# A two-layer attention and mixture network on one core: the A_up rows of the mixture fetched for all four choices at once, staged, and moved by DMA

## The diff under test

The tables' halves stay as they are in value, but A_up's columns are regrouped by output row, so that one matmul of 128 stationary columns (four output rows n of each of four blocks x) meets all four groups as 512 moving columns. Its result has partitions 32x to 32x+31 for block x and holds all four groups in the free dimension. It is evicted, weighted, to a staging place in `hid`, and 32 DMA transfers of 128 KB each for a mixture take it from partitions 32x to partitions 32g. These transfers are issued in two halves, 24 by SyncE and 8 by ScalarE. The place `fa` now holds the output row outside and the token inside, so "second_up" reads a token's weights with a step of 128 elements. The order of the fetch jobs changes to two A jobs, one B job, four times, and then the four B jobs left.

```diff
@@ -453,15 +453,21 @@
         k = TABLES[n]
         whole = self.whole[k]
         pool.wait_ge(self.table_in[n], 16)
-        nc.gpsimd.tensor_copy(self.tab_hm[k][0:EXPERTS, :], whole[:]).then_inc(self.split_link, 1)
+        if k == "A_up":
+            by_group = lambda v: v.rearrange("e (n x i) -> e x n i", x=4, i=D1)
+            rows = whole[:].rearrange("e (x n i) -> e x n i", x=4, i=D1)
+        else:
+            by_group, rows = lambda v: v, whole[:]
+        hi, lo, mid = by_group(self.tab_hm[k][0:EXPERTS, :]), by_group(self.tab_lo[k][0:EXPERTS, :]), by_group(self.mid[:])
+        nc.gpsimd.tensor_copy(hi, rows).then_inc(self.split_link, 1)
         pool.wait_ge(self.split_link, count + 1)
-        nc.gpsimd.tensor_tensor(whole[:], whole[:], self.tab_hm[k][0:EXPERTS, :], ALU.subtract).then_inc(self.split_link, 1)
+        nc.gpsimd.tensor_tensor(rows, rows, hi, ALU.subtract).then_inc(self.split_link, 1)
         pool.wait_ge(self.split_link, count + 2)
         if n:
             pool.wait_ge(self.mid_moved, 16 * n)
-        nc.gpsimd.tensor_copy(self.mid[:], whole[:]).then_inc(self.mid_done, 1)
+        nc.gpsimd.tensor_copy(mid, rows).then_inc(self.mid_done, 1)
         pool.wait_ge(self.mid_done, n + 1)
-        nc.gpsimd.tensor_tensor(self.tab_lo[k][0:EXPERTS, :], whole[:], self.mid[:], ALU.subtract).then_inc(self.split_link, 1)
+        nc.gpsimd.tensor_tensor(lo, rows, mid, ALU.subtract).then_inc(self.split_link, 1)
         pool.wait_ge(self.split_link, count + 3)
         nc.gpsimd.memset(self.tab_lo[k][EXPERTS:P, :], 0.0).then_inc(self.split_link, 1)
         pool.wait_ge(self.split_link, count + 4)
@@ -908,18 +914,19 @@
             index = small(16).bitcast(U32).rearrange("p (h e) -> p h e", h=2)
             indexf = small(4).rearrange("p (h k) -> p h k", h=2)
             gap = small(8).rearrange("p (n h) -> p n h", n=4)
-            wide = small(4 * D1).rearrange("p (k h o) -> p k h o", k=2, h=2)
+            wide = small(4 * P).rearrange("p (k h o) -> p k h o", k=2, h=2)
             one_b = small(2 * P).bitcast(BF16).rearrange("p (g t) -> p g t", g=4)
             pick = small(2 * P).bitcast(BF16).rearrange("p (g t) -> p g t", g=4)
-            weight = small(2 * P).rearrange("p (k t) -> p k t", k=2)
+            weight = small(4 * P).rearrange("p (k t) -> p k t", k=4)
             s = self.layernorm_state(c)
             self.names += 1
             units = [c.enter_context(nc.psum_tensor(f"pair{u}_{self.names}", [P, 2 * BANK], F32)) for u in range(4)]
             filled, by_dve, by_act = sem(c, "filled"), sem(c, "by_dve"), sem(c, "by_act")
-            routed, exp_ready, gelu_done, zeroed, stored = (
-                sem(c, n) for n in ("routed", "exp_ready", "gelu_done", "zeroed", "stored"))
+            routed, exp_ready, gelu_done, zeroed, stored, moved = (
+                sem(c, n) for n in ("routed", "exp_ready", "gelu_done", "zeroed", "stored", "moved"))
             block = c.enter_context(nc.Block())
-            fa_up = fa[:].rearrange("p (t o) -> p t o", o=F1)
+            fa_up = fa[:].rearrange("p (o t) -> p o t", o=F1)
+            stage = hid[:].rearrange("p (g n) t -> p g n t", g=4)
             fb_up = fb[:].rearrange("p (t o) -> p t o", o=F1)
             fa_dn = fa[:].rearrange("p (t k o) -> p t k o", k=2, o=D1)
             fb_dn = fb[:].rearrange("p (t k o) -> p t k o", k=2, o=D1)
@@ -928,7 +935,9 @@
 
             JOBS = [("xt", j) for j in range(4)] + [("logits", 0), ("tok", 0), ("route", 0)]
             JOBS += [("tok", j) for j in range(1, 4)] + [("pick", 0), ("weigh", 0)]
-            JOBS += [("fetch_up", w, j) for j in range(NU) for w in range(2)]
+            for j in range(NU // 2):
+                JOBS += [("fetch_up", 0, 2 * j), ("fetch_up", 0, 2 * j + 1), ("fetch_up", 1, j)]
+            JOBS += [("fetch_up", 1, j) for j in range(NU // 2, NU)]
             JOBS += [("first_up", 0)]
             for j in range(NU):
                 JOBS += [("first_up", j + 1)] * (j < NU - 1) + [("second_up", j)]
@@ -964,6 +973,12 @@
                 if n >= 4:
                     emptied(pe, JOBS[n - 4])
                 return units[n % 4]
+
+            def place_rows(half, x, g):
+
+                of = slice(8 * half, 8 * half + 8)
+                to = fa_up.rearrange("p (x n) t -> p x n t", x=4)
+                return to[32 * g:32 * g + 32, x, of, :], stage[32 * x:32 * x + 32, g, of, :]
 
             keep_clock = lambda b, n: self.keep_clock(b, n, self.tab_hm["A_up"][:, 0:BANK])
 
@@ -1037,17 +1052,26 @@
                         pe.wait_ge(routed, ROUTE_STEPS * job[1] + W_READY)
                         for g in range(4):
                             if job[1] == 0:
-                                ins = nc.tensor.matmul(b[32 * g:32 * g + 32, 0:P], wide[:, g % 2, g // 2, :], self.ident[:],
+                                ins = nc.tensor.matmul(b[:, g * P:(g + 1) * P], wide[:, g % 2, g // 2, :], self.ident[:],
                                                        start=True, stop=True)
                             else:
                                 for k in range(2):
-                                    ins = nc.tensor.matmul(b[32 * g:32 * g + 32, k * P:(k + 1) * P], wide[:, k, g // 2, :],
-                                                           self.ident[:], start=True, stop=True)
+                                    ins = nc.tensor.matmul(b[32 * g:32 * g + 32, k * P:(k + 1) * P],
+                                                           wide[:, k, g // 2, 0:D1], self.ident[:], start=True, stop=True)
                     elif kind == "fetch_up":
                         _, w, j = job
                         if w == 0 and j == 0:
                             emptied(pe, ("pick", 0))
-                        hm, lo = (self.tab_hm["B_up"], self.tab_lo["B_up"]) if w else (self.tab_hm["A_up"], self.tab_lo["A_up"])
+                        if w == 0:
+                            for u in range(2):
+                                n4 = 2 * j + u
+                                for tab in (self.tab_hm["A_up"], self.tab_lo["A_up"]):
+                                    ins = nc.tensor.matmul(b[:, u * BANK:(u + 1) * BANK], tab[:, n4 * P:(n4 + 1) * P],
+                                                           pick.rearrange("e g t -> e (g t)"),
+                                                           start=tab is self.tab_hm["A_up"], stop=tab is self.tab_lo["A_up"])
+                            ins.then_inc(filled, 1)
+                            continue
+                        hm, lo = self.tab_hm["B_up"], self.tab_lo["B_up"]
                         for o in range(8):
                             at = (8 * j + o) * D1
                             for g in range(4):
@@ -1060,7 +1084,7 @@
                         j = job[1]
                         if j == 0:
                             all_emptied(pe, [("tok", q) for q in range(4)])
-                            all_emptied(pe, [("fetch_up", w, k) for w in range(2) for k in range(NU)])
+                            all_emptied(pe, [("fetch_up", 1, k) for k in range(NU)])
                         for l in range(UP):
                             for par in range(2):
                                 rows = slice(64 * par, 64 * par + 64)
@@ -1070,10 +1094,12 @@
                     elif kind == "second_up":
                         j = job[1]
                         emptied(pe, ("first_up", j))
+                        if j == 0:
+                            pe.wait_ge(moved, 2 * 16 * 16)
                         for l in range(UP):
                             for par in range(2):
                                 rows = slice(64 * par, 64 * par + 64)
-                                ins = nc.tensor.matmul(b[rows, l * F1:(l + 1) * F1], fa_up[rows, UP * j + l, :],
+                                ins = nc.tensor.matmul(b[rows, l * F1:(l + 1) * F1], fa_up[rows, :, UP * j + l],
                                                        part[rows, j % 2, l, :], start=True, stop=True)
                     elif kind == "fetch_down":
                         _, w, j = job
@@ -1146,7 +1172,9 @@
                 step(nc.vector.tensor_scalar(gap[:, 2, :], gap[:, 1, :], 1.0, None, ALU.add))
                 step(nc.vector.reciprocal(gap[:, 2, :], gap[:, 2, :]))
                 step(nc.vector.tensor_tensor(gap[:, 3, :], gap[:, 1, :], gap[:, 2, :], ALU.mult))
-                nc.vector.tensor_copy(wide, gap[:, 2:4, :].unsqueeze(3).broadcast_to([P, 2, 2, D1])).then_inc(routed, 1)
+                many = D1 if layer else P
+                nc.vector.tensor_copy(wide[:, :, :, 0:many],
+                                      gap[:, 2:4, :].unsqueeze(3).broadcast_to([P, 2, 2, many])).then_inc(routed, 1)
                 count[0] += 1
                 assert count[0] == ROUTE_STEPS * layer + W_READY
 
@@ -1171,19 +1199,19 @@
                     elif kind == "pick":
```

(18 more changed lines are left out.)

## What the kernel has to compute

```python
def kmoe(x_flat, W_router, A, B, scale, bias, ...):          # 256 tokens of 1024 values, 64 experts, top 2
    logits = x_flat @ W_router.T
    vals, idx = jax.lax.top_k(logits, top_k)
    probs = jax.nn.softmax(vals, axis=-1)
    xs = x_flat.reshape(-1, d_in1, d_in2)                     # up: 32 x 32
    Ag = A[idx]                                               # up: 64 x 32 for each token and choice
    Bg = B[idx]
    Y = jnp.einsum('nkoi,nij,nkpj->nkop', Ag, xs, Bg)
    out = jnp.einsum('nkop,nk->nop', Y, probs).reshape(-1, d_out1 * d_out2)
    return out * scale + bias

h = kmoe(x_flat, W_up, A_up, B_up, ...)
h = gelu(h)
y = kmoe(h, W_down, A_down, B_down, ...)
```

## Where the time went without the edit

| what | before |
|---|---|
| median of 3 runs | 1211.19 us (1210.61 to 1217.27) |
| profiled execution, its own time | 1218.25 us |
| its span in the trace | 1216.5 us |
| granted TensorE clock, mean | 0.929 |
| PE, DVE, ACT, POOL busy | 83%, 61%, 47%, 19% |
| DMA, mean over the span | 15 GB/s |

### Profiler output for the unedited kernel

How to read it: one execution, slowest core, us unless ns; L and a number is a source line. 1 busy time by engine, 2 the same in 40 slices (tenths; PEclk the granted TensorE clock), 3 DMA queues, 4 the chain that set the end, 5 groups by cost and what they waited for, 6 DMA issues and landing times. The chain is left out here.

```text
span 1216.5 us, 32949 instructions
## 1 busy us (share of the span) xinstructions
PE 1012.1 (83%) x13656; PEld 528.5 (43%) x13656; DVE 747.3 (61%) x1428; ACT 572.5 (47%) x1077; POOL 230.9 (19%) x370
## 2 busy tenths in 40 slices
PE   6888888888888887878999888888888888659998
PEld 4412222222222222368888623333333332449887
DVE  5688787878878781332433686578777780432433
ACT  2106666766666678454321004455565657234311
POOL 5501244260720000100100432202222000100100
PEclk9759999999999999999999957779999999899998
DMA  7100000000000000000000370000000000000000
GB/s 175 36 0 2 1 10 10 1 9 0 9 1 0 0 0 1 1 4 4 3 2 3 118 91 1 5 6 9 10 10 2 10 9 10 10 4 5 3 11 28
DMA packets 77768, 18.74 MB, mean 15 GB/s; under 512 B 67712, under 2 KB 76928, under 8 KB 77248
## 3 DMA queue, kind: packets, MB, share of 16 engines
q1 hardware_dynamic: 76320, 16.39, 7.3%
q10 hardware_dynamic: 1312, 0.43, 0.1%
HBM read 9.48 MB, written 5.24 MB: 12 GB/s over the span
## 5 line engine op out<-in xcount | busy, mean ns | idle before, releaser
L795 ACT ACTIVATE probs<-score 128x512 f32<-128x512 f32 (+3 forms) x896 | 436.6, 553 | 352.6 <-PE score L643 218.3
L825 DVE TENSOR_REDUCE mx<-unit 128x1 f32<-128x1024 f32 x256 | 301.1, 1219 | 35.0 <-PE unit L707 34.5
L707 PE MATMUL unit<-kt,qt_max 56*128 56x512 bf16 (+3 forms) x896 | 252.3, 394 | 66.9 <-DVE mx L821 28.9
L643 PE MATMUL score<-qt,kt 56*128 56x512 bf16 (+3 forms) x896 | 271.8, 371 | 29.1 <-ACT probs L795 23.8
L670 PE MATMUL weighted<-probs,v_aug 128*32 128x512 f32 (+3 forms) x1792 | 227.2, 579 | 11.0 <-ACT ysum L785 7.1
L821 DVE CUSTOM_DVE_ANT_0 masked<-unit,late 128x128 bf16<-128x128 f32 (+7 forms) x256 | 183.7, 755 | 42.1 <-PE unit L707 39.7
L707 PEld LDWEIGHTS unit<-kt,qt_max 56*128 56x128 bf16 x896 | 54.1, 96 | 288.5 <-DVE mx L825 127.4
L643 PEld LDWEIGHTS score<-qt,kt 56*128 56x128 bf16 x896 | 71.2, 94 | 144.2 <-ACT probs L795 108.3
L600 POOL COPY v_aug<-qkv 128x256 f32<-128x256 f32 x14 | 5.6, 402 | 400.7 <-PE weighted L670 400.7
L670 PEld LDWEIGHTS weighted<-probs,v_aug 128*32 128x32 f32 x1792 | 36.8, 109 | 62.6 <-issue 40.8
L1098 PE MATMUL pair<-fa,hid 64*64 64x64 f32 x1024 | 59.8, 278 | 2.8 <-DVE fb L1187 2.8
(11 more groups left out here) (180 smaller groups left out, 1292.4 us busy)
## 6 DMA issues: line engine op xcount, KB each, us to landing
scratch_qkv<-rows SPq DMA_DIRECT2D x8, 384.0 KB, 3.5
qkv<-scratch_qkv SPq DMA_DIRECT2D x32, 96.0 KB, 3.1
x<-in_L_attn_a_x SPq DMA_DIRECT2D x4, 256.0 KB, 4.9
wd<-in_L_ffn_W_down SPq DMA_DIRECT2D x1, 1024.0 KB, 8.2
router_dn<-router_dn SPq DMA_DIRECT2D x1, 1024.0 KB, 6.7
scratch_y<-y SPq DMA_DIRECT2D x8, 128.0 KB, 4.5
yrows<-scratch_y SPq DMA_DIRECT2D x8, 128.0 KB, 2.2
out<-x SPq DMA_DIRECT2D x8, 128.0 KB, 1.9
```

The costliest lines, as they stand in the source:

```text
L643: ins = nc.tensor.matmul(score[u % 3][:, off:BANK], kt[par][rows, g // 2, kb * P:kb * P + P], qt[par][rows, g // 2, qh * BANK + off:(qh + ...
L707: ins = nc.tensor.matmul(ubuf[:, h:end], qt_max[rows, pair, t * P:t * P + P], kt[par_prep][rows, pair, h:end], start=True, stop=True)
L795: nc.scalar.activation(probs[:, u % NP, off:BANK], score[u % 3][:, off:BANK], ACT.Exp, scale=scale).then_inc(probs_ready, 1)
L825: nc.vector.reduce_max(mx[:, pair, t, g:g + 1], ubuf[:, 0:width], AXX).then_inc(unit_done, 1)
```

## A guess before measuring

The prediction took TensorE to set the time where the change acts. Its terms, 2 x (-10 + 13 + 5) = +16 us, gave 1227 us, 8 times in 10 between 1208 and 1243 us; slower by over 0.5% had 0.74.

## Measured

The edit cost 2.1% of the run time.

| what | before | after |
|---|---|---|
| median of the runs | 1211.19 us | 1234.85 us (1233.96 to 1241.47) |
| profiled execution, its own time | 1218.25 us | 1233.96 us |
| its span in the trace | 1216.5 us | 1232.2 us |
| granted TensorE clock, mean | 0.929 | 0.937 |
| matmul records of PE | 13,656 | 12,680 |

The kernel became slower: the ratio to the kernel before is 1.021, with a 95% interval of 1.015 to 1.027.

The account below looks back on a forecast made before the run.

Parts of the forecast that it names:

- this step of the forecast: In second_up: 512 weight loads of `fa`, read with a step of 128 elements, cost 13 us more a mixture, all on the path.
- The fetch stage's own gain: In the fetch stage: wide matmuls remove nearly all "issue" idle time, 19 us in place of 29, minus 10 us a mixture.
- The step that failed: Between fetch and second_up: transfers end at about 29 us, second_up could start at 23 us, waiting about 5 us a mixture.
- the transfers' term: Ahead of second_up: 4.2 MB at 200 GB/s take 21 us, starting some 7 us into the fetch; plus 5 us a mixture.

## Afterwards

### Why the prediction came out right, and where one step failed

**The main cause** of the slowdown from 1211.19 to 1234.85 us is the step of 128 elements in second_up's stationary operand. The forecast took its price from the loads of first_down, which have the same shape and step: 13 us a mixture. Measured: the 512 weight loads went from 15.7 to 29.1 us, 13.4 us a mixture, in a stage in which TensorE had been busy for 19.7 of 20 us. The kernel before with this step alone took 25 us more (ratio 1.021, 1.015 to 1.026), and the changed kernel without it took 1212.62 us, no different from before (0.998, 0.991 to 1.004). So this step of the forecast was right in mechanism and size.

The Trainium skill, "SBUF — State Buffer", section "Door 1: The DMA port swizzle", says that SBUF is read in lines of 16 bytes and that an access which crosses to a new line pays for it. The trace agrees: with fp32 elements 512 bytes apart a load record took a median of 202 ns, with neighbouring ones 135 ns. No run here had a step between these two, so the 16 bytes themselves are not shown.

**The fetch stage's own gain** was put at 10 us a mixture, a stage of 19 us in place of 29, since the narrow matmuls left TensorE idle for "issue" (time in which it waits for nothing that the profile shows) and the wide ones wouldn't. That holds for the fetch by itself. With only 8 of the 32 transfers left, all issued by SyncE, and the step taken out, the stage took 19.4 us (first fetch matmul at 523.61 us, first_up at 542.97 us). Second_up started 24.6 us after VectorE's eviction of `pick`, the one-hot matrix that the fetch reads. In the kernel before that way was 34.1 us in the first mixture and 37.2 us in the second. The kernel took 1190.18 us (0.983, 0.972 to 0.993).

**The step that failed** is how the transfers and the fetch stage overlap. The forecast had the stage end after 19 us, and second_up wait about 5 us for the transfers. In the changed kernel the fetch stage was 26 us long (from the first recorded fetch matmul at 524.63 us to first_up at 550.60 us), and nothing waited for the transfers. The forecast priced a transfer by its bytes, 4.2 MB at 200 GB/s, and their end came out as forecast, shortly before 554 us. What it left out is what a transfer costs the engine that issues it. ScalarE issued 8 of them in 9.01 us, and its last three evictions of B_up stood behind them. So TensorE idled for 7.20 us, and then ran at the lower level of its clock (granted 0.50) at the start of first_up, about 1.9 us more (5.84 against 3.95 us for the same work).

The two terms can be measured apart by the way from the eviction of `pick` to second_up. The fetch's gain, forecast at 10 us a mixture, was 9.5 us in the first (34.1 to 24.6 us) and 12.6 us in the second (37.2 to 24.6 us), where the kernel before had met a spell of low clock (granted 0.50 from 1098 to 1100 us). The transfers, forecast at 5 us, gave 8.5 us of it back in the first (24.6 to 33.1 us) and 8.7 us in the second (24.6 to 33.3 us). Forecast sum: 2 x (13 - 5) = +16 us. By the traces, over both mixtures: 2 x 13.4 for the step, 22.1 of gain (9.5 + 12.6) and 17.2 of cost (8.5 + 8.7) give +21.9 us, and the medians differ by 23.7 us. The total came near because the largest term was right. In the transfers' term there was luck: they cost 8.6 us a mixture on average and by another way, and a larger gain of the fetch in the second mixture made up for a part of it.

**Why the transfers ate the gain**: with one issuing queue, their number and not their bytes. With all 32 issued by SyncE, ScalarE was free and first_up started 5.9 us earlier, but the issues took 23.35 us and second_up waited 6.50 us for them. The kernel took 1247.75 us, no better than with ScalarE's help. With a quarter of the bytes in as many transfers, and without the step, the issues still took 23.05 us and second_up still waited 8.51 us, with the DMA engines busy at 0.18 (1216.43 us). The same 1.05 MB a mixture in 8 transfers took 5.11 us to issue, and 1190.18 us for the kernel. With both queues issuing, as in the changed kernel, the DMA engines were busy at 0.99 with 204 GB/s, so there the bytes come close behind as a limit. Whether they also stretched ScalarE's issues (1.13 us each, on average) is open. That fewer and larger transfers of all the bytes would leave some of the gain was not tried.

The Trainium skill, "DMA: Bandwidth & Descriptors", section "Issuing engines are not separate DMA queues", says that issuing from several engines saves only the sequencers' issuing time, which is usually small beside the transfer. The first half fits: the 32 issues were over in 19.29 us with both engines issuing, in 23.35 us with SyncE alone. The second holds here for a single transfer and not for a row of them. One issue of SyncE took a median of 0.59 us, against 2.5 us from issue to landing. But transfers overlap and the issues of one engine don't: on average 0.73 us an issue stood against 0.64 us for the bytes of one transfer (131 KB / 204 GB/s, an estimate from the trace). For a row of 32 the measurement decides.

### What to carry to other kernels

When a layout change moves a step into a stationary operand, look for a line of the same shape that already has the step: its load pace is the price, and it is paid in full where TensorE is the limit, as it was here. Price a transfer twice, once by its bytes and once by the time that it takes from the engine that issues it; an engine that still has evictions to do is a bad place for a row of issues, and to move them all to a free engine doesn't help once their number is the limit. A gain in one stage is only there if the transfers that it makes necessary are both issued and landed by the time the next stage starts.

### What the runs showed of the hardware that was not expected

The time to issue a transfer from SBUF to SBUF over 32 partitions did not depend on its size, at 32 and at 128 KB: from one queue 23.35 us for 32 of 128 KB, 23.05 us for 32 of 32 KB. In both the median issue took 0.59 us, and a few took up to 1.85 us, which makes the average of 0.72 to 0.73 us; what held these few up is open. On ScalarE 8 issues took 9.01 us while SyncE was issuing too, 1.13 us each, and after the activation under way no other started until the last was issued. Whether the time of an issue belongs to the transfer or to its 32 partitions is open as well: no run changed their number.
